# The sixth of nine chunks gets its expert results by read-back and VectorE adds, in place of adding transfers, with a new order of work

## The diff under test

Chunk 5 joins `PLAIN`. Its x1 is added by VectorE in `shared`, not by a transfer; four units of taking out the shared result go from ScalarE to VectorE; its two halves of `ybuf` are read by `back` into `ex`, the softmax's buffer, once the last chunk's sums and products are through; four more adds run on VectorE in `mix`. Three adding transfers of 512 KB each go away, two plain reads of 512 KB come. All entries of `URG` and most of `AHEAD` are new, so all five lists change.

```diff
-    PLAIN = range(CHUNKS - 3, CHUNKS)
+    PLAIN = range(CHUNKS - 4, CHUNKS)
     SCALED = OFF[PLAIN[0]] // 2
-    LATE = {c: 2 * sum(TILE[a] for a in PLAIN if a < c) for c in PLAIN}
+    LATE = {c: 2 * sum(TILE[a] for a in range(CHUNKS - 3, c)) for c in PLAIN if c >= CHUNKS - 3}
...
-        URG = {('sp', 'load'): -69.4, ('dve', 'ln1a'): -175.7, ('pool', 'inv1'): -83.9,
+        URG = {('sp', 'load'): -58, ('dve', 'ln1a'): -144.1, ('pool', 'inv1'): -86.4, ('dve', 'scores'): 164.8,
...
-        AHEAD = {'back': 1.5, 'block': 0.8, 'chain': 0.2, 'copy': 0.2, 'down': 0, 'eo': 0, 'exp': 0.4,
+        AHEAD = {'back': 0.8, 'block': 3, 'chain': 0.4, 'copy': 0.2, 'down': 0, 'eo': 0, 'exp': 0.4,
...
-                put("sp", "back", ("back", c), 1.0, [(("post", covered(c)), 3.)] + waits(("SUM", CHUNKS - 1, SUMMED[-1][-1])))
+                put("sp", "back", ("back", c), 1.0, [(("post", covered(c)), 3.)] + waits(("SUM", CHUNKS - 1, SUMMED[-1][-1]), ("sum", CHUNKS - 1, 1)))
...
+        flat_ex = ex[:].rearrange("p t h j -> p (t h j)")
...
         def late(c, k):
             n = TILE[c]
+            if c == CHUNKS - 4:
+                return flat_ex[:, k * n * D:(k + 1) * n * D].rearrange("p (t d) -> p t d", t=n)
...
                 sp.wait_ge(s["o"], sums_to(CHUNKS - 1, NH))
+                if c == CHUNKS - 4:
+                    sp.wait_ge(s["sum"], 2 * CHUNKS)
```

More of the change, by code:

```diff
@@ L141, in planned @@
-        AHEAD = {'back': 1.5, 'block': 0.8, 'chain': 0.2, 'copy': 0.2, 'down': 0, 'eo': 0, 'exp': 0.4,
-                 'gather': 0.8, 'inv1': 0.8, 'inv2': 0.8, 'ln1a': 0.2, 'ln1b': 0.4, 'post': 0.4,
-                 'residual': 0.8, 'result': 1.5, 'scatter': 3, 'scores': 0.2, 'sil': 0.2, 'slow': 1.5,
-                 'sum': 0.4, 'sums': 3, 'tab': 0, 'turn': 0.2, 'upR': 0, 'upS': 0, 'values': 0.2, 'xrT': 0.8}
+        URG = {('sp', 'load'): -58, ('dve', 'ln1a'): -144.1, ('pool', 'inv1'): -86.4, ('dve', 'scores'): 164.8,
+               ('act', 'ln1b'): -110.5, ('act', 'exp'): -27.5, ('dve', 'values'): -56.8,
+               ('pe', 'sums'): -104.1, ('dve', 'sum'): 121.8, ('dve', 'chain'): -60, ('act', 'chain'): -14.1,
+               ('pool', 'inv2'): -40.7, ('pe', 'chain'): -146.5, ('act', 'again'): 55, ('dve', 'tab'): -120.7,
+               ('pool', 'scatter'): -85.9, ('pool', 'residual'): -2.5, ('pool', 'gather'): -108.9,
+               ('sp', 'result'): -77.4, ('act', 'nsum'): 131.6, ('dve', 'slow'): -78.7, ('sp', 'zero'): 71.2,
+               ('sp', 'back'): 23.9, ('dve', 'mix'): -93.6, ('sp', 'block'): -119.7, ('dve', 'copy'): 29.3,
+               ('pe', 'turn'): -90.7, ('act', 'xrT'): -96.6, ('pe', 'upR'): 38, ('pool', 'post'): 25.9,
+               ('pe', 'upS'): 138.3, ('act', 'sil'): -40.7, ('dve', 'eo'): -90.8, ('pe', 'down'): -169.3,
+               ('act', 'yr'): -68.4, ('act', 'scaled'): -139.9, ('dve', 'xo'): -38.9}
@@ L145, in planned @@
+        AHEAD = {'back': 0.8, 'block': 3, 'chain': 0.4, 'copy': 0.2, 'down': 0, 'eo': 0, 'exp': 0.4,
+                 'gather': 0.8, 'inv1': 0.8, 'inv2': 1.5, 'ln1a': 0, 'ln1b': 1.5, 'post': 3, 'residual': 0.8,
+                 'result': 0, 'scatter': 3, 'scores': 0.4, 'sil': 0.2, 'slow': 0.2, 'sum': 0, 'sums': 0.8,
+                 'tab': 0, 'turn': 0, 'upR': 3, 'upS': 0.8, 'values': 0.2, 'xrT': 3}
         HOP = .15
```

## The computation

```python
x = x + tanh(g_xattn[0]) * attention(layernorm(x), ctx, ctx)   # per token: 16 heads of 8, the heads
                                                               # attend to each other, causal mask, softmax
xf = layernorm(x).reshape(-1, 128)
shared = (silu(xf @ sw1) * (xf @ sw3)) @ sw2                   # 128 -> 256 -> 128
logits = xf @ router_w.T + experts_bias                        # 8 experts
rw, sel = top_k(logits, 2); rw = softmax(rw)
moe = sum over the two chosen experts e of rw_e * ((silu(xf @ w1[e]) * (xf @ w3[e])) @ w2[e])
out = x + tanh(g_ffn[0]) * (moe + shared)
```

## Where the time went without the edit

| what | value |
|---|---|
| median of three runs | 568.05 us |
| the profiled execution, its time | 571.73 us |
| its span | 570.0 us |
| PE busy | 461.5 us (81%) |
| DVE busy | 463.7 us (81%) |
| ACT busy | 343.5 us (60%) |
| POOL busy | 350.1 us (61%) |
| chain that ended last: PE, DVE, POOL, issue, ACT, DMA | 46%, 17%, 12%, 9%, 7%, 5% |
| `xr<-rows_in`, 142 transfers, median to landing | 2.6 us |
| TensorE's granted clock, whole execution | 0.928 |

### Profiler output for the unedited kernel

How to read it: one execution, slowest core, us unless ns; L and a number is a source line. 1 busy time by engine, 2 the same in 40 slices (tenths; PEclk the granted TensorE clock), 3 DMA queues, 4 the chain that set the end, 5 groups by cost and what they waited for, 6 DMA issues and landing times.

```text
span 570.0 us, 11670 instructions
## 1 busy us (share of the span) xinstructions
PE 461.5 (81%) x3016; PEld 386.1 (68%) x3016; DVE 463.7 (81%) x1001; ACT 343.5 (60%) x1103; POOL 350.1 (61%) x367
## 2 busy tenths in 40 slices
PE   0255864981999999999999999999799999978760
PEld 0244442651768976987798689968699988877750
DVE  8999899999799999999999999999586337543224
ACT  4418639727885994899499759932582544433220
POOL 2100622387157778776777677887747778787471
PEclk9996885996799999999999999999799999998895
DMA  6601130016645692677168645752655565669587
GB/s 226 172 5 69 38 116 5 6 42 184 191 116 140 184 260 67 191 203 217 50 207 210 183 131 184 214 155 65 184 167 160 159 202 120 162 152 216 170 221 256
DMA packets 61024, 85.51 MB, mean 150 GB/s; under 512 B 10094, under 2 KB 35962, under 8 KB 60960
## 3 DMA queue, kind: packets, MB, share of 16 engines
q1 hardware_dynamic: 49440, 59.18, 35.6%
q0 software_dynamic: 11232, 25.58, 17.3%
q10 hardware_dynamic: 288, 0.00, 0.0%
HBM read 59.14 MB, written 25.71 MB: 149 GB/s over the span
## 4 chain that ended last, share of the span: by engine, by line
PE 46%; DVE 17%; POOL 12%; issue 9%; ACT 7%; DMA 5%; SPq 2%; DVEq 0%; POOLq 0%; ACTq 0%
PE ps_g L1352 14%; PE ps_y L1385 10%; PE ps_o L1280 8%; PE ps_g L1334 6%; POOL rows_in L746 6%; DVE work L841 4%; DVE work L846 4%; PE ps_o L1278 4%; POOL ybuf L754 3%; ACT xn L1129 3%; DVE pv L873 3%; POOL rstd L721 2%; PE ps_r L1318 2%; DMA ybuf<-yr,xr 2%; DMA xr<-rows_in 1%
## 5 line engine op out<-in xcount | busy, mean ns | idle before, releaser
L754 POOL DMA_INDIRECT ybuf<-yr,xr x142 | 145.0, 1021 | 72.5 <-issue 47.7
L746 POOL DMA_INDIRECT rows_in<-xn,idx x128 | 143.0, 1117 | 39.1 <-issue 38.8
L1352 PE MATMUL ps_g<-xrT,wq 128*128 128x128 f32 x1136 | 144.0, 282 | 6.6 <-ACT xrT L1223 6.3
L1352 PEld LDWEIGHTS ps_g<-xrT,wq 128*128 128x128 f32 x1136 | 136.6, 197 | 8.6 <-ACT xrT L1223 7.6
L1385 PE MATMUL ps_y<-w2s,eo 128*128 (+1 forms) x824 | 114.4, 283 | 15.9 <-issue 5.9
L1385 PEld LDWEIGHTS ps_y<-w2s,eo 128*128 128x128 f32 x824 | 105.0, 196 | 30.1 <-issue 24.9
L1053 DVE TENSOR_TENSOR eo<-sil,ps_g 128x512 f32<-128x512 f32 (+1 forms) x104 | 70.0, 674 | 50.4 <-PE ps_g L1352 36.3
L1280 PE MATMUL ps_o<-pv,ident 128*128 128x512 f32 (+9 forms) x288 | 102.2, 476 | 2.8 <-DVE pv L873 2.8
L873 DVE TENSOR_TENSOR pv<-ex,ct 128x512 f32<-128x512 f32 (+21 forms) x144 | 90.4, 651 | 7.1 <-PE ps_o L1280 5.6
L841 DVE TENSOR_TENSOR work<-xn,ct 128x512 f32<-128x512 f32 (+21 forms) x144 | 93.6, 651 | 1.4 <-issue 1.1
L846 DVE TENSOR_REDUCE work<-work 128x64 f32<-128x512 f32 (+21 forms) x144 | 92.6, 648 | 0.0
(11 more groups left out here) (129 smaller groups left out, 498.5 us busy)
## 6 DMA issues: line engine op xcount, KB each, us to landing
wq<-wall SPq DMA_DIRECT2D x104, 256.0 KB
xr<-rows_in SPq DMA_DIRECT2D x142, 65.0 KB, 2.6
xo<-ybuf POOLq DMA_DIRECT2D x10, 512.0 KB, 7.1
xt<-in_x SPq DMA_DIRECT2D x7, 512.0 KB, 5.0
ct<-in_ctx SPq DMA_DIRECT2D x7, 512.0 KB, 6.2
out<-xo SPq DMA_DIRECT2D x7, 512.0 KB
xo<-x POOLq DMA_DIRECT2D x5, 512.0 KB
ybuf<-yr,xr POOLq DMA_INDIRECT x142
```

Source lines behind the costliest of these rows:

```text
L746: pool.indirect_dma_start(rows_in, bass.IndirectOffsetOnAxis(ap=idx[:, c % 2, k, t:t + 1], axis=0), xn2[:, c % XN, k, t], None).then_inc(s ...
L754: pool.indirect_dma_start(ybuf, bass.IndirectOffsetOnAxis(ap=xr_i[:, BLOCK[c, r + a] % XG, D + 1:DW], axis=0), yr[:, i % YR, a], None, bou ...
L1352: last = nc.tensor.matmul(ps_g[n % 2][:, half, q % HC, a * P:(a + 1) * P], wq[:, b % WR, q * P:(q + 1) * P], xrT[:, i % 3, a * P:(a + 1) * P],
```

## Measured

New time over old: 0.9946, so faster.

With the change the kernel takes 564.83 us, the median of 20 runs (562.65 to 569.84), against 568.16 us of the kernel before in runs beside them (565.43 to 573.01): 3.3 us less, a ratio of 0.9946 with a 95% interval of 0.9923 to 0.9968. The profiled execution after has a span of 563.8 us, the one of before 570.0 us.

The account below looks back on a forecast made before the run. From 510 us on it took the chain through GpSimd's queue and transfers as the bound; gains of about 2.5, 1 and 1 to 1.5 us, less 1 us, gave about -4 us: 564 us, range 554 to 573.

Parts of the forecast that it names:

- The middle of the kernel is not concerned: Between 180 and 420 us TensorE is busy 232 of 240 us, VectorE 227; no adding transfer sets the pace.
- The last read-back gives back about 1 us: At the end, the last read-back of ybuf, 4.97 us long before, was to get about 1 us shorter.
- The late block of rows gives back about 2.5 us: After 510 us a load of rows takes 8.08 us, median 2.6; about 2.5 of the 5.5 us excess returns.
- GpSimd's issues give 1 to 1.5 us on the chain: Two ybuf adding transfers fewer at the end save GpSimd about 2.3 us, some 1 to 1.5 on the chain.
- The four shared results on VectorE cost 1 us: Moved to a nearly full stretch of VectorE, they take 4 x 0.48 = 1.9 us; half, 1 us, should show.
- The four adds stay off the path: Chunk 5's four further adds on VectorE, some 2.8 us, fit into its gaps and should not lengthen the path.

## Looking back

### Why the prediction was right in its sum and wrong in two of its steps

The time came out where it was forecast, 564.83 us for 564, in the range of 554 to 573, and on the forecast side.

The main cause is that chunk 5's two late adding transfers are gone, not the new order of work. With chunk 5's new way on the old lists the kernel took 564.85 us, with the new lists and the old way 568.35 us, and with those two transfers left out and nothing in their place 563.8 us, against 568.0 us before. In the traces, one execution of each kernel, most of it lies in the last 25 us: from TensorE's last turn of rows to the end, the two kernels that issue three adding transfers from 536 us on need 24.2 and 24.9 us, the six with one or none 20.1 to 22.7. The granted clock does not carry the gain: over whole executions its median is 0.933 before and 0.938 after, but 0.934 with the two transfers left out.

Point by point:

- **The middle of the kernel is not concerned.** Right. TensorE was busy 232.1 of 240 us between 180 and 420 us before, 231.6 after.
- **The last read-back gives back about 1 us.** Right in kind; the size depends on the lists. It fell from 4.97 to 3.29 us between before and after, and from 4.97 to 2.99 with the new way on the old lists; against the new lists with the old way it fell from 3.97 to 3.29 only. A term that the sum did not have comes with it: the time from the last add to the end fell from 3.45 to 2.46 us. The read-back ends where the DMA engines are full. In the trace of after, from 544 to 564 us in slices of half a microsecond, the rates are:

```profile
GB/s 221 213 299 356 414 426 426 410 418 377 283 180 262 230 361 411 426 426 418 395 125 9 0 0 0 86 119 373 287 410 438 401 410 401 221 0 217 307 0 0
```

  From 558.5 to 561 us, where the last read-back ends beside two written results, the rate is 401 to 438 GB/s. The Trainium skill, "Perfetto Trace Analysis", section "Roofline", puts the 16 DMA engines of a core together at about 435 GB/s; the trace agrees. What shares the engines there lengthens the read-back: with one of chunk 4's adding transfers moved beside it, it took 5.24 us, and 5.58 in a second such run.
- **The late block of rows gives back about 2.5 us, with adding transfers out of the way.** This step failed. TensorE did wait for such rows before (start, us, instruction, idle time and what ended it):

```profile
517.13 0.33 PE L1318 MATMUL ps_r<-ident,xr 128*128 128x128 f32 x1 [2.14 <-DMA xr<-rows_in]
...
531.21 0.33 PE L1318 MATMUL ps_r<-ident,xr 128*128 128x128 f32 x1 [2.32 <-DMA xr<-rows_in]
```

  But the adding transfers near these waits were not the ones that went away. GpSimd's timeline of before:

```profile
511.47 1.91 POOL L771 DMA_DIRECT2D xo<-ybuf  x2
...
521.42 1.93 POOL L771 DMA_DIRECT2D xo<-ybuf  x2
...
542.91 1.91 POOL L771 DMA_DIRECT2D xo<-ybuf  x2
...
556.93 1.01 POOL L771 DMA_DIRECT2D xo<-ybuf  x1
```

  They go chunk by chunk: those at 511 and 521 us belong to chunks 2 to 4, and chunk 5's are the second at 542.91 and the one at 556.93, behind the last load of rows. The waits themselves did become shorter: from 500 us on TensorE waited 4.8, 2.9 and 2.1 us for rows in the three kernels without chunk 5's new way, and 0 to 1.05 us in the five with it. The gain does not follow them. With the new lists, the stretch from the last chunk's x1 on VectorE to TensorE's last turn takes 103.1 us with the old way and its 2.1 us of waiting, and 102.3 to 103.8 with the new way. With the old lists it takes 106.0 us before, 103.6 with the two transfers left out and 101.6 with the new way. And the kernel with chunk 5's two transfers left out was as fast as the kernel after with a wait of 2.91 us at 515 us. It has the same lists as the kernel before up to 537 us, and yet needed 43.0 us from the turn of pair 60 to the last turn, where the kernel before needed 45.4 (blocks are turned in pairs; pair 60 is the one of about 500 us). The clock takes part in this: about a microsecond after each of its two waits the kernel before had its granted clock fall to half, from about 518 to 521 us and from about 532 to 535, while the other kept 1.00 from 480 to 545 us in spite of its wait. This scatter between equal stretches is as large as the term that was forecast, so no part of the gain can be assigned to it.
- **GpSimd's issues give 1 to 1.5 us on the chain.** This failed too. Near the end GpSimd waits for ScalarE's results, not for its own issues: 1.53 us ahead of the last four posts before, 1.81 us after. From the last product to the start of the last post it is 3.2 us before (552.4 to 555.6) and 3.6 after (549.0 to 552.6).
- **The four shared results on VectorE cost 1 us.** Not seen. VectorE's last step for the last chunk's x1 begins at 437.3 to 439.8 us in the three kernels that leave these results on ScalarE (the kernel before, the new lists with the old way, and the one with chunk 5's two transfers left out), and at 437.3 to 437.9 in the four that have them on VectorE and mix chunk 5 near 490 us, as the kernel after does.
- **The four adds stay off the path.** Right for the end, wrong on the way. In the kernel after they stand ahead of a gating product in VectorE's list from 491.7 to 494.5 us, and TensorE waited 0.59 us for it. From that x1 to the turn of pair 60 the kernel after needs 65.2 us, the new lists with the old way, which have no such adds, 62.3. Of these 2.9 us the clock makes 0.9: it was 0.50 from 502 to 508 us, and the eight matmuls ahead of that turn took 2.06 us against 1.15. To the last turn it is 103.8 and 103.1. What is lost at 495 us is given back by 540, within the scatter of such stretches. Moving the adds to a later gap measured 562.85 us, not separable from 564.83.

So the sum was right partly by luck. Its terms, 4.5 to 5 us of gain less 1, make 3.5 to 4, but 3.5 to 4 of the gain were put on the late block and on GpSimd's issues, where the traces show none that can be assigned, while the end behind the last product gave 1.6 us (new lists) to 3.4 us (old lists).

What stays open is the part of the place. In the kernel after, one of chunk 4's adding transfers was moved from 540 us to the very end, beside the last read-back. That read-back became 2 us longer, and yet the kernel took 564.8 us. In its trace the stretch from TensorE's last turn to its last product is 1.4 us shorter: ahead of the last product but one TensorE stood idle for 1.15 us in the kernel after, and here not at all. Over the traces of all eight kernels it stood there for 0.4 to 1.7 us where GpSimd had begun to issue adding transfers 4.2 to 5.8 us earlier, and not where the last was older. How a transfer holds TensorE there is not shown.

### What to carry to other kernels

When results are collected by a series of adding transfers, those that are issued in the last stretch can cost time, and can be worth removing even where the engine that takes over the adds has to do more: here VectorE did four more adds of 0.69 us, and the kernel gained 3.3 us. Removing them paid; that the very last place is the costly one is not shown, for a transfer moved there changed nothing in the time. Before a late transfer is blamed for a wait, look up which of the series it is and when it was issued; a share of the time in a chain does not tell that. And where a change of structure comes with a new order of all work, try each with the other's half: two runs showed that the order, most of the diff's lines, did nothing measurable here.

### What the runs showed of the hardware that was not expected

The transfers of GpSimd's queue, posts of 512-byte rows and adding transfers together, held the DMA engines about twice as long per MB as SyncE's plain ones (33.9% for 1.85 MB against 43.2% for 4.98 MB, in the last 30 us of the kernel before). And TensorE's waits for loaded rows differ between two executions of the same stretch of program: 2.14 and 2.32 us in one (at 517 and 531 us), a single one of 2.91 us in the other. About a microsecond after each of the first two the granted clock fell to half for some 3 us; after the longest it stayed at 1.00.
